# A four-layer graph network: the second layer's three parts put into one order of beats

## The edit

The layer's parts become kinds of beats: "d" is a pair, "e", "s" and "f" are the first, second and third piece of a chunk of 1a, "n" a batch norm, "b" and "c" a chunk of 1b and 1c. One list, built by `layer1_beats`, gives the order for every engine; the barriers between 1a, 1b and 1c are gone. In 1a a chunk now comes every 2 pairs for the first 15 chunks and every 1.5 pairs for the others, which leaves 17 of the 102 "d" beats for later: 6 spread over 1b and 11 over 1c. To let them run together, 1b and 1c move to other banks and tiles. The edge fields are gathered as int32 words and used in place as indices (no copies on GpSimd). The destination rows get a ring of three, and their spill to DRAM is issued by ScalarE. In 1c the spilled rows are loaded into `rows_o`, the tile from which the sums are stored, and no longer into a ring of their own.

```diff
+def run_beats(beats, stages, counts):
+    done = dict.fromkeys(counts, 0)
+    for kind in beats:
+        n = done[kind]
+        done[kind] += 1
+        for lag, stage in stages.get(kind, ()):
+            if 0 <= n - lag < counts[kind]:
+                stage(n - lag)
...
+        def layer1_beats():
+            due = {}
+            for c in range(CHUNKS + 1):
+                at = 2 + (3 * c + min(c, CHUNKS - EARLY_MAP)) // 2
+                if c < CHUNKS:
+                    due.setdefault(at, []).append("e")
+                    due.setdefault(at + 1, []).append("s")
+                due.setdefault(at + 2, []).append("f")
+            beats, last = [], max(due)
+            for n in range(last + 1):
+                beats += sorted(due.get(n, []), key="fse".index) + ["d"] * (n < last)
+            left = PAIRS + 4 - last
+            second = left * 2 // 5
+            beats += ["n"] + spread_beats(["b"] * (CHUNKS + 2), ["d"] * second) + ["n"]
+            return beats + spread_beats(["c"] * (CHUNKS + 3), ["d"] * (left - second))
...
         def dense2_sync(sp, slow):
-            run_steps(PAIRS, [(0, loads), (5, store_x3), (5, store_out)] + slow, CHUNKS)
+            loads(0)
+            loads(1)
+            return {"d": [(-2, loads), (4, store_x3), (4, store_out)]}
...
         def layer1a_pool(pool, nmax, emax):
-            def tables(c):
-                pool.wait_ge(pay_in[c % 4], 64 * (c // 4) + 64)
-                nc.gpsimd.tensor_copy(slice_of(src_t, c, G), pay[:, c % 4, :, 0])
-                nc.gpsimd.tensor_copy(slice_of(weight_t, c, G), pay[:, c % 4, :, 2])
-                nc.gpsimd.tensor_copy(slice_of(dst_t, c, G), pay[:, c % 4, :, 1]).then_inc(tables_ready, 1)
-                pool.wait_ge(tables_ready, c + 1)
...
+            fields(0)
+            for c in range(CHUNKS):
+                if c + 1 < CHUNKS:
+                    fields(c + 1)
+                pool.wait_ge(pay_in[c % 2], 64 * (c // 2) + 64)
+                gather_src(c)
+                gather_dst(c)
                 if EARLY_MAP + c < CHUNKS:
                     map_ends(pool, nmax, EARLY_MAP + c)
-
-            return [(0, 0, fields), (0, 1, tables), (0, 1, gather_src), (1, 1, gather_dst), (1, 1, late_map)]
...
         def layer1a_scalar(a):
+            def spill(c):
+                wait(a, ne.scaled, c + 1)
+                a.dma_start(dst_rows[c].rearrange("p (g d) -> p g d", g=G), ends_d[c % 3][:, :, 0:P]).then_inc(l1_spilt[c % 3], 16)
...
         def layer1c_sync(sp):
+            masks = mask_load(sp, 1, scanned1, mask_in1)
+
+            def rows_in(c):
+                if c == 0:
...
+                if c >= 4:
+                    l1c_spilt.wait(sp, c - 4)
+                sp.dma_start(rows_o[:, c % 4, :, 0:P], dst_rows[c].rearrange("p (g d) -> p g d", g=G)).then_inc(l1c_rows[c % 4], 16)
+
+            def rows_out(c):
                 wait(sp, l1c_ready, c + 1)
                 sp.dma_start(state_ends[c].rearrange("p g d -> p (g d)"),
                              rows_o[:, c % 4].rearrange("p g d -> p (g d)")).then_inc(l1c_spilt[c % 4], 16)
 
-            run_steps(CHUNKS, [(0, mask_load(sp, 1, scanned1, mask_in1)), (0, row_load(sp, lambda c: dst_rows[c], l1c_ready, l1c_rows)),
-                               (3, end_rows_out)])
-            l1c_spilt.wait_all(sp)
-            sp.sem_inc(ends2_stored, 1)
+            return {"c": [(0, rows_in), (0, masks), (3, rows_out)]}
...
             def add(c):
                 s = c % 4
                 wait(v, l1c_turned, c + 1)
                 l1c_rows.wait(v, c)
-                if c >= 4:
-                    l1c_spilt.wait(v, c - 4)
                 v.tensor_copy(rows_o[:, s, :, P], slice_of(count_t[:, 1, :], c, G))
-                v.tensor_tensor(rows_o[:, s, :, 0:P], rows4(banks[c % 2][:, :]), rows4(x1_slots[s]), ALU.add).then_inc(l1c_ready.sem, 1)
+                v.tensor_tensor(rows_o[:, s, :, 0:P], rows4(banks[5 + c % 2][:, :]), rows_o[:, s, :, 0:P],
+                                ALU.add).then_inc(l1c_ready.sem, 1)
...
-            dense2_sync(sp, layer1a_sync(sp))
-            phase_end(sp, "layer1a")
-            phase_end(sp, "layer1b")
-            layer1c_sync(sp)
-            phase_end(sp, "layer1c")
+            run_beats(LAYER1, {**dense2_sync(sp), **layer1c_sync(sp)}, COUNTS)
+            for s in range(4):
+                sp.wait_ge(dense_out[s], 48 * len(range(s, BLOCKS, 4)))
+            l1c_spilt.wait_all(sp)
+            sp.sem_inc(ends2_stored, 1)
+            phase_end(sp, "layer1")
```

More of the change, by code:

```diff
@@ L34, in run_steps, with spread_beats @@
                 stage(n // 2 - lag)
+def run_beats(beats, stages, counts):
[6 more added lines that the diff above has]
+                stage(n - lag)
+def spread_beats(first, second):
+    beats, taken = [], 0
+    for i, kind in enumerate(first):
+        beats.append(kind)
+        while taken < len(second) and (taken + 1) * len(first) <= (i + 1) * len(second):
+            beats.append(second[taken])
+            taken += 1
+    return beats
 def build_gnn(nc, x, src, dst, edge_weight, wself_t, wneigh_t, bias0, e1_src_t, e1_dst_t, e1_b, e1_g, e1_be,
@@ L62, in build_gnn @@
     before_line = dram("before_line", (2, 2 * P))
-    payload = dram("payload", (E, 4))
+    payload = dram("payload", (E, 3), I32)
     e_rows = dram("e_rows", (P * TILES, P))
@@ L304, in build_gnn @@
         (l2_norm,) = in_turn("l2_norm", CHUNKS)
[L305 to L308, removed]
+        (l1_copied, l1b_act, l1c_act) = in_turn("l1_copied_and_later", CHUNKS, CHUNKS, CHUNKS)
+        (l1_copied_d, scanned1) = in_turn("l1_copied_d_and_later", CHUNKS, CHUNKS)
+        (l1_mm, l1b_mm, l1c_turned) = in_turn("l1_mm_and_later", CHUNKS, CHUNKS, CHUNKS)
+        (l1_hidden, l1b_hidden, l1c_ready) = in_turn("l1_hidden_and_later", CHUNKS, CHUNKS, CHUNKS)
         (d2_root, l2_root) = in_turn("d2_root_and_later", PAIRS, CHUNKS)
@@ L358, in build_gnn @@
         sort_marks = []
-        tables_ready, pay_in = sem("tables_ready"), sems("pay_in", 4)
+        pay_in = sems("pay_in", 2)
         block = ctx.enter_context(nc.Block())
@@ L501, in index_of, with field_of @@
             return bass.IndirectOffsetOnAxis(ap=table[:, at:at + 1], axis=0)
+        def field_of(field, t, g):
+            at = t * G + g
+            return bass.IndirectOffsetOnAxis(ap=pay[:, at, field:field + 1], axis=0)
         def scan(v, t, op, mask_ring, bank, dest, scanned, read_by):
@@ L635, in scatter0_pool @@
             l0_out.wait_all(pool)
+        def layer1_beats():
[13 more added lines that the diff above has]
+            return beats + spread_beats(["c"] * (CHUNKS + 3), ["d"] * (left - second))
+        LAYER1 = layer1_beats()
+        COUNTS = {"d": PAIRS, "e": CHUNKS, "s": CHUNKS, "f": CHUNKS, "n": 2, "b": CHUNKS, "c": CHUNKS}
         len_small = sb("len_small", [P, 4, 2, 2 * G])
@@ L641, in build_gnn, with dense2_sync @@
         scrap = [square, rows4(banks[7][:, :])]
-        def dense2_sync(sp, slow):
+        def dense2_sync(sp):
             def loads(t):
@@ L674, in d2_in, with dense2_vector @@
             return 16 * len(range(b % 12, BLOCKS, 12)) + 16 * (b // 12) + 16
-        def dense2_vector(v, slow):
+        def dense2_vector(v):
             nd = norm_d.begin("d2")
@@ L725, in final_x, with dense2_scalar @@
                 v.tensor_tensor(final[0:n, b % 2, :], x3_slots[b % 4][0:n], quiet[0:n, :], ALU.add).then_inc(d2_ready.sem, 1)
[L727 to L736, removed]
+            return {"d": [(0, stats), (3, clamp), (0, lambda t: nd.spread(v, t)),
+                          (3, invert), (2, lambda t: leak(2 * t)), (0, lambda t: nd.between(v, t)), (0, lambda t: centre(2 * t)),
+                          (0, lambda t: nd.variance(v, t)), (2, lambda t: leak(2 * t + 1)), (0, lambda t: centre(2 * t + 1)),
+                          (3, lambda t: new_x(2 * t)), (3, lambda t: new_x(2 * t + 1)),
+                          (3, lambda t: final_x(2 * t)), (3, lambda t: final_x(2 * t + 1))]}
+        def dense2_scalar(a):
             def copy(b):
@@ L765, in length, with dense2_tensor @@
                 nc.scalar.activation(len_small[:, t % 4, 1], len_small[:, t % 4, 0], ACT.Sqrt).then_inc(d2_root.sem, 1)
[L767 to L771, removed]
+            return {"d": [(1, lambda t: copy(2 * t)), (2, lambda t: squares(2 * t)), (1, lambda t: copy(2 * t + 1)),
+                          (1, lambda t: nd.root(a, t)), (1, lambda t: fifth(2 * t)), (2, lambda t: squares(2 * t + 1)),
+                          (1, lambda t: fifth(2 * t + 1)), (2, length)]}
+        def dense2_tensor(p):
             def turn(b):
@@ L789, in product @@
                 last.then_inc(d2_mm.sem, 1)
[L791 to L797, removed]
-        TURNED_S, TURNED_D, PRODUCT = 5, 6, 4
[L800 to L805, removed]
+            return {"d": [(1, lambda t: product(2 * t)), (0, lambda t: turn(2 * t)), (1, lambda t: product(2 * t + 1)),
```

(142 more changed lines are left out.)

40 lines of the change are left out of this document (15 added, 25 removed).

## The program it belongs to

```python
deg_isqrt = max(segment_sum(ones, dst), 1) ** -0.5
h = relu(layernorm(x)); x = x + L0(h)      # per source node the max of h[dst]; then one dense product
h = relu(layernorm(x))                     # layer 1, sparse: x changes only in the rows of dst nodes
e = concat([h[src], h[dst]], axis=1)
e = e @ W1.T + b1
e = relu(batchnorm(e))                     # mean and variance over all 25,000 edges
e = e @ W2.T + b2
e = relu(batchnorm(e))                     # again over all edges
x = x + segment_sum(e, dst, 100000)
h = relu(layernorm(x))                     # layer 2: dense h @ W1 for all nodes, plus messages at dst nodes
msg = (h[src] @ W1 + h[src] * h[dst] @ W2) * deg_isqrt[src] * deg_isqrt[dst]
n = segment_sum(msg, dst) + h @ W1
x = x + unit_length(leaky_relu(n, 0.2))
h = relu(layernorm(x)); x = x + L3(h)      # layer 3: coef from degrees, sum at dst, two products
```

## The kernel as it stood

| | us |
|---|---|
| median of 3 runs (lowest, highest) | 3302.62 (3300.91, 3305.55) |
| the profiled execution | 3298.23 |
| its span | 3296.4 |
| GpSimd busy in the span | 2377.8 (72%) |
| VectorE busy | 2217.2 (67%) |
| ScalarE busy | 1773.6 (54%) |
| TensorE busy | 1765.4 (54%) |
| chain of waits, by engine | GpSimd 30%, VectorE 20%, issue 17%, ScalarE 13%, DMA 10% |
| a chunk of 1a, distance from one to the next, 1300 to 1345 us | 22.5 (GpSimd with hardly a gap) |
| the same, 1500 to 2050 us | 18.85 (VectorE with hardly a gap) |
| GpSimd's three copies of a chunk's fields to tables | 0.7 |
| first activation of 1b; last one's statistics | about 2123; 2189 |
| first sum of 1c; first gather of layer 2 | 2196; 2371.9 |
| issue of one transfer from SyncE in 1c | 0.34 to 0.46 |

### Profiler output for the unedited kernel

How to read it: one execution, slowest core, us unless ns; L and a number is a source line. 1 busy time by engine, 2 the same in 40 slices (tenths; PEclk the granted TensorE clock), 3 DMA queues, 4 the chain that set the end, 5 groups by cost and what they waited for, 6 DMA issues and landing times.

```text
span 3296.4 us, 39840 instructions
## 1 busy us (share of the span) xinstructions
PE 1765.4 (54%) x8759; PEld 1312.2 (40%) x8759; DVE 2217.2 (67%) x8157; ACT 1773.6 (54%) x5706; POOL 2377.8 (72%) x2314
## 2 busy tenths in 40 slices
PE   0101999994333255556666666664066663554453
PEld 0101766663333244444554544323055553332231
DVE  6631888884333378889999999768088886433332
ACT  0001999994333256667777777773077775322221
POOL 4776777778888777777777777777755553777777
PEclk9999999996555567777777777785578887655556
DMA  6334999975554376666666666338144453322222
GB/s 226 97 86 159 299 305 290 256 210 57 54 55 49 65 189 165 177 186 220 208 212 221 201 209 220 108 105 283 39 108 118 121 124 83 92 82 85 86 86 65
DMA packets 379389, 494.51 MB, mean 150 GB/s; under 512 B 72071, under 2 KB 200637, under 8 KB 379154
## 3 DMA queue, kind: packets, MB, share of 16 engines
q1 hardware_dynamic: 288210, 389.28, 37.7%
q0 software_dynamic: 90944, 102.70, 16.4%
HBM read 247.13 MB, written 246.22 MB: 150 GB/s over the span
## 4 chain that ended last, share of the span: by engine, by line
POOL 30%; DVE 20%; issue 17%; ACT 13%; DMA 10%; PE 6%; SPq 3%; ACTq 0%; DVEq 0%; POOLq 0%
ACT na_h L277 7%; POOL src_row_t L561 7%; POOL rows_ab L1067 7%; POOL out_x L1226 6%; POOL state L632 5%; DMA state<-rows_ab,end_t 4%; DVE nd_stat L238 4%; DVE xin L715 4%; DMA out_x<-feat_cd 3%; DVE ne_stat L238 3%; POOL feat_b L524 2%; POOL feat_cd L524 2%; DVE feat_cd L725 2%; ACT feat_a L452 2%; ACT feat_cd L452 1%
## 5 line engine op out<-in xcount | busy, mean ns | idle before, releaser
L1067 POOL DMA_INDIRECT rows_ab<-state,src_row_t x392 | 393.6, 1004 | 270.1 <-ACT na_h L277 119.5
L787 PE MATMUL bank<-m1w,feat_a 128*128 128x128 f32 x1568 | 292.1, 347 | 211.2 <-DVE feat_b L696 140.1
L787 PEld LDWEIGHTS bank<-m1w,feat_a 128*128 128x128 f32 x1568 | 277.1, 260 | 273.5 <-issue 242.3
L632 POOL DMA_INDIRECT state<-rows_ab,end_t x196 | 304.4, 1553 | 59.8 <-issue 47.9
L238 DVE BATCH_NORM_STATS2 ne_stat<-rows_ab 128x6 f32<-128x128 f32 x392 | 85.2, 280 | 370.3 <-DMA rows_ab<-state,src_row_t 369.8
L827 POOL DMA_INDIRECT rows_o<-state,src_t x196 | 207.0, 1056 | 100.2 <-issue 90.7
L837 POOL DMA_INDIRECT rows_o<-state,dst_t x196 | 231.1, 1179 | 59.7 <-issue 59.4
L561 POOL DMA_INDIRECT src_row_t<-row_of,src_t x196 | 219.4, 1119 | 65.0 <-issue 65.0
L261 ACT ACTIVATE ne_small<-ne_small,eps_col 128x4 f32<-128x4 f32 (+1 forms) x147 | 43.4, 295 | 388.9 <-DVE ne_small L256 388.9
L277 ACT ACTIVATE na_h<-xin,nd_small 128x128 f32<-128x128 f32 x528 | 249.3, 744 | 0.5 <-DVE nd_small L270 0.5
L810 POOL DMA_INDIRECT pay<-payload,idx_dst x196 | 202.1, 1031 | 61.5 <-issue 59.5
(11 more groups left out here) (226 smaller groups left out, 6602.8 us busy)
## 6 DMA issues: line engine op xcount, KB each, us to landing
state<-rows_o SPq DMA_DIRECT2D x244, 260.0 KB, 4.0
state<-xin SPq DMA_DIRECT2D x195, 256.0 KB
out_x<-feat_cd SPq DMA_DIRECT2D x195, 256.0 KB
rows_ab<-state SPq DMA_DIRECT2D x131, 260.0 KB, 4.5
xin<-in_x SPq DMA_DIRECT2D x131, 256.0 KB, 4.8
mask<-mask_line SPq DMA_DIRECT2D x196, 128.0 KB, 3.3
xin<-state SPq DMA_DIRECT2D x98, 256.0 KB, 2.7
xin<-state SPq DMA_DIRECT2D x64, 260.0 KB
```

What stands on the lines that cost most here:

```text
L632: pool.indirect_dma_start(out=state, out_offset=index_of(end_t[:, 0, :], c, g), in_=messages[c % 4][:, g, :], in_offset=None, compute_op=A ...
L787: last = nc.tensor.matmul(banks[2 + b % 2][0:n, g * P:(g + 1) * P], feat_a[:, b % 2, g * P:g * P + n], W["m1w"][:, :], start=True, stop=True)
L1067: pool.indirect_dma_start(out=rows_ab[:, s, g, 0:width], out_offset=None, in_=source, in_offset=index_of(src_row_t[:, :], c, g), bounds_ch ...
```

## Expected

GpSimd was to bound 1a, ending near 2040 us, 1b near 2150, then SyncE's store waits to bind 1c: 225 plus 20 us put layer 2 near 2395 instead of 2372, later layers unchanged. Forecast 3325 us, range 3262 to 3375.

## Measured

Change in run time: +2.9%.

The changed kernel takes 3396.7 us (3395.66 to 3399.0, 4 runs) against 3301.87 us (3300.91 to 3305.55) before: a ratio of 1.0286 with a 95% interval of 1.0268 to 1.0304, 2.9% slower.

The account below looks back on a forecast made before the run.

Parts of the forecast that it names:

- the path would leave the gathers of the sources' row numbers: Start of layer 2: row numbers end near 2280 us, 90 earlier, but that gain is lost as the path moves to 1c.
- SyncE's load in 1c would wait for the store issued one beat earlier: 1c: each beat's load of chunk c waits until the store of chunk c-4 has landed, 3.6 us.
- 225 us and 20 us of delays: 1c: 49 chunks take 225 us, plus 20 for delays and the last store; layer 2 starts near 2395.
- The chunk was put at 4.6 us: 1c: the store's landing and two more issues of 0.4 us make a chunk cost about 4.6 instead of 2.3 us.
- the 185 that the prediction gave it for VectorE alone: 1c on VectorE: eleven beats of pairs bring 70 us more, about 185; if that bound, 3270 us in all.
- six pairs would add 35 us to the 67 of 1b: 1b: 67 us before, about 35 more for six deferred pairs, so it ends near 2150 us.
- 15 chunks at 21.7 and 34 at 16.3 end its gathers near 1995: 1a: GpSimd sets the pace at these us per chunk; its gathers end near 1995 us instead of 2086.
- a gather at 1.0 us with a gap of 0.3: 1a on GpSimd, 1.5 pairs to a chunk: twelve such gathers need 15.6 us, in practice about 16.3.
- The range, 3262 to 3375: Whole kernel: forecast 3325 us, inside this range 8 times in 10; slower than before with chance 0.61.

## Looking back

### Why the prediction missed, and where it was right

The main cause of the measured outcome, 3396.7 instead of 3301.9 us: the part of the program ahead of layer 2 is now bound first by GpSimd's gathers (in 1a, where the edges' rows are gathered) and then by the order of SyncE's transfers (in 1c, where the new destination rows are stored), and each of them runs slower than it must. The first gather of layer 2 moved from 2371.9 to 2463.8 us, 92 of the 95 us. With one input of VectorE's last sums of a pair read from PSUM, which ends the hold-up of the gathers, the changed kernel took 3306.5 us, 90 less. With 1c's loads put where they need not wait for a store it took 3332.4, 64 less, and with both 3248.4, 148 less and 53 less than before the change. So the change brings time where these two costs are gone, and they eat more than that. How much of the 53 us the sums from PSUM would have brought the old kernel was not run. In its first 15 chunks, where its gathers set the pace, the hold-up came to 11 us in all (39 gathers of 1.32 us in the mean against 1.04), which is an estimate of what it could have gained there.

- That the path would leave the gathers of the sources' row numbers, which GpSimd issues behind 1a, for 1c was right. They ended at 2347 us and GpSimd then idled 116 us for the stored rows.
- That SyncE's load in 1c would wait for the store issued one beat earlier was right, and so was the size. The prediction gave 1c 225 us and 20 us of delays; from its first activation to the first gather of layer 2 it took 249. SyncE waited 117.9 us for landings in 42 waits. The chunk was put at 4.6 us, though the terms named for it, 3.6 for the landing and two issues of 0.4, give 4.4; the mean from the first activation to the last was 4.8, with the pairs in it. With pairs taken out of 1b and 1c altogether 1c still ran at 4.4 us a chunk, and with loads that need no such wait it took 190 us, close to the 185 that the prediction gave it for VectorE alone.
- That six pairs would add 35 us to the 67 of 1b (batch norm, second product, statistics) was right: it ran from 2104.5 to about 2203, 98 us.
- The step that failed is the term "15 chunks at 21.7 and 34 at 16.3 end its gathers near 1995". Its mechanism was right, GpSimd does bound 1a, but the two periods were mis-sized: the chunks took 23.9 and 17.6 us, and the last gather started at 2057.5. Those 62 us are nearly all of the miss of 72. The term took a gather at 1.0 us with a gap of 0.3 from medians. The mean was 1.18 in 1a, because the 77 gathers (of 588) that overlapped the last sums of a pair took 2.30 us. With the second input of those sums in PSUM the periods were 21.35 and 16.1 us, about the two that were forecast.
- The range, 3262 to 3375, allowed for a slower or faster 1c and hardly for a slower GpSimd. The kernel before shows the hold-up too, but smaller, and from 1500 us on, where VectorE was the limit, GpSimd had slack for a gather of 1.9 us. In its first 15 chunks, where GpSimd was the limit, a chunk took 22.56 us: 20.8 for sixteen gathers, 0.7 for its three copies and 1.1 for all else, and of this 1.1 some 0.7 were held-up gathers already. The three copies did go, but "all else" grew by 2.0 us, nearly three times what they had cost, to 3.1, of which held-up gathers make 2.5 (28 of 2.39 us in the mean).

The rule of the Trainium skill that bears on it (page "SBUF — State Buffer", section "Who interferes with whom") is that a VectorE instruction with two SBUF inputs contends with a GpSimd instruction that reads SBUF. The two forms of the sum agree with it: with both inputs in SBUF the gathers over the sums took 2.2 to 2.3 us under either operation, with one in PSUM 1.10. It doesn't agree everywhere: the centring of a block (a broadcast mean and the rows, both in SBUF, 0.69 us) was overlapped by over 0.5 us by 136 gathers without the final sums near, with a mean of 1.04 us. And in the kernel before, whose sums also had both inputs in SBUF, 28 gathers that started 0.51 to 0.53 us ahead of them took 1.00.

### What to carry to other kernels

When a change moves the bound to another engine, price that engine by its mean under the new neighbours, not by its median: look for its slow instructions in the old trace and ask what ran beside them, since while it had slack they cost nothing. A queue that runs everything in one order must not wait for the landing of what it issued a beat ago; if a ring is merged to save memory, a tile that the same loop has finished reading (here the slices of `hidden`) can take its place. And one bad number is not a bad idea: with both costs gone, the rearranged kernel was 1.8% faster than the kernel before, which kept its sums from SBUF.

### What the runs showed of the hardware

- A GpSimd gather that meets two back-to-back VectorE sums of 128x512 float32 with both inputs in SBUF takes mostly 2.2 to 2.7 us instead of 1.00 in the changed kernel, and ends some 0.87 us after they end. This holds for tensor_tensor and scalar_tensor_tensor alike, and all but goes when one input is in PSUM (1.10 in the mean).
- Where the gather starts matters to less than a tenth of a microsecond. In the changed kernel the 37 (of the whole trace) that started 0.31 to 0.33 us ahead of the sums took 2.47 us, the 14 at 0.57 to 0.59 took 2.74, and of the 22 at 0.81 to 0.83 all but one took 1.00. In the kernel before, the 28 at 0.51 to 0.53 took 1.00 and the next one was held up less (1.37 in one pair). But nine at 0.58 to 0.59 took 1.01 there and four at 0.31 to 0.33 about 1.0, where one row-number gather at 0.32 took 2.47. So the distance to the sums alone doesn't tell which gather is caught; what else does was not tested.
- Eight short VectorE instructions in a row with two SBUF inputs (0.27 us each) stand just ahead of the sums, and lengthened a gather that started in their first half by some 0.1 us (1.11 in one pair). With the sums' second input in PSUM, 15 gathers that started 0.32 us ahead of the sums took 1.27 and 9 at 0.56 to 0.59 took 1.51 to 1.54, though 4 at 0.54 to 0.56 took 1.00: some are held up until these short ones end. Why the centring does so little was not tested.
- Reading the second input from PSUM costs VectorE nothing here: a median of 675 ns against 680 for the scalar_tensor_tensor form and 682 for the sums of the kernel before.
